# Routed tiles in a two-layer mixture-of-experts kernel: slot numbers inverted by one-hot products and rows gathered per tile

## The chip, the cores and the metric

The kernel runs on one core of a Trainium2 chip. The metric is the device time of one execution in microseconds. Before the change the median of three runs is 392.36 us (391.69 to 393.56). A core has five engines that work side by side, each through its own list of instructions in order: TensorE (PE, products; PEld loads their weights), VectorE (DVE), ScalarE (ACT), GpSimd (POOL) and SyncE (SP, which here only issues DMAs). They wait for one another by semaphores. SBUF is the memory on the core, PSUM the banks into which TensorE writes; DMA engines move data between these and DRAM.

## The reference

`x` has 4 x 256 rows of 256 elements. Four blocks follow one another, each on the layer normalisation of `x`, each added to `x` with a gate:

```python
x = x + jnp.tanh(g_xattn[0]) * _L0_xattn_ref(_layernorm(x, axis=-1), ctx_2048)
x = x + jnp.tanh(g_ffn[0]) * _L0_ffn_ref(_layernorm(x, axis=-1), ...)
x = x + jnp.tanh(g_xattn[1]) * _L1_xattn_ref(_layernorm(x, axis=-1), ctx_2048, ctx_2048)
x = x + jnp.tanh(g_ffn[1]) * _L1_ffn_ref(_layernorm(x, axis=-1), ...)
```

The first block is a product with quantised operands, the third an attention with 8 heads of 32 channels in each of the 4 batches. The second and fourth are mixtures of experts, and the change is in these:

```python
shared = jax.nn.silu(x @ sw1.T) * (x @ sw3.T) @ sw2.T            # layer 0, H = 341
logits = x @ wr.T
probs = jax.nn.softmax(logits, axis=-1)
top_p, top_i = jax.lax.top_k(probs, K)                           # K = 2 of E = 8 experts
top_p = top_p / jnp.sum(top_p, axis=-1, keepdims=True)
...
return shared + jnp.einsum('bsed,bse->bsd', eo, gates)
```

Each row goes through a shared expert and through two of eight routed ones, chosen by its own scores; the two results are weighted with the row's gates and added. In layer 1 the hidden size is 224, a bias is added to the scores for the choice alone, the gates are not normalised, and they multiply the routed input instead of the output.

## The kernel before

**Tiles.** The 1024 rows are 8 tiles of 128 rows (NT = 8). There are 2048 (row, expert) pairs. In each layer the pairs are sorted by expert into slots, an expert's slots rounded up to whole tiles, so that each routed tile of 128 slots belongs to one expert. There are at most 24 routed tiles (ROUTED); with this data layer 0 has 20 and layer 1 has 18. A layer first works through the 8 shared tiles and then through the routed ones, in one pipeline with one step per tile: TensorE computes the two up products (`up`, line 784), ScalarE the silu of one (line 595), VectorE its product with the other (`hidden`, line 965 or 1251), TensorE transposes the result (`transpose_h`, line 793), VectorE copies it out of PSUM (line 1259), TensorE computes the down product (`down`, line 803), VectorE drains it (`drain_y`). A routed tile's input is transposed first (`transpose_x`, line 811).

**Routing.** At the head of a layer VectorE normalises the rows into `rows[0]`, ScalarE copies them into `rows[1]`, TensorE transposes them and computes the scores, VectorE takes the two best (`choose`), and TensorE ranks the pairs by two products with triangles of ones (lines 834 and 835). From the ranks VectorE computes a slot for every pair (`place`, lines 1186 to 1232), while TensorE waits with the hidden transposes of tiles 0 and 1. A row in memory has 258 elements: 256 values, the number of its pair and its gate. POOL then writes the 16 groups of 128 rows to their slots in DRAM (`xg`) with 16 indirect DMAs (`dispatch`, line 402), after VectorE's `slots_ready`. When all have landed SP loads the routed tiles from there, two ahead of TensorE (`load_slots`, line 299); POOL copies pair number and gate out of each (`keep_meta`, line 409). A tile's result goes to the row of its pair in `yd` by an indirect DMA of POOL (`scatter_back`, line 415). At the end of a layer SP loads `yd`, POOL adds a row's two results (line 439) and VectorE adds them to `x` (line 1316).

**Slot memory.** Slots that no pair takes must still hold a row number outside of the data, so the whole of `xg` is written before the scatters: POOL builds the pattern in the memory of W1 (`fill`), and SP stores it, 3.1 MB, to each layer's `xg` (lines 285 and 292).

**Order of the loads.** SP issues `ctx_t`, `x` and layer 0's shared weights, waits for the pattern, and issues its store, `ctx_n`, the four loads of layer 0's routed weights, and the second store. W1 can be loaded only after this; SP issues its nine loads between the slot loads of layer 0. ScalarE's own DMA queue carries five small loads from the start: the two gates, the bias, and the score weights `wr` of both layers. All five count on one semaphore, for which ScalarE waits ahead of the tanh of the gates (line 500); the square root of the first normalisation (line 506) stands behind it.

**Loops.** Number and experts of the routed tiles are known only on the chip. The engines run the steps in hardware loops whose body is a pair of tiles, with a branch for the pairs that may not exist (`each_pair`, line 256), and read the expert's place in the weights from `expert_at`.

The rows below also touch work of the two other blocks: in the first one VectorE's quantisation (line 965 at 34 us, on 1,024 elements) and TensorE's bf16 products (line 726), in the attention POOL's products that prepare the queries (line 459).

## Time and profile before

| | before |
|---|---|
| median of three runs | 392.36 us |
| the profiled execution's span | 390.5 us |
| PE busy, its weight loads | 286.9 us (73%), 202.5 us |
| DVE busy | 208.9 us (53%) |
| ACT busy | 132.9 us (34%) |
| POOL busy | 123.8 us (32%) |
| moved by DMA | 45.57 MB in 22,199 packets |
| share of the chain that ended last | PE 40%, DVE 18%, issue 14%, POOL 12%, DMA 8% |

The profile is one execution, recorded by the chip's profiler, and it has a page and a trace that answers questions. Busy time is an average over stages: in the first 45 us TensorE does little, in the two mixtures it is nearly always busy, and between them VectorE and ScalarE work on the attention. The chain of work that ended last follows the program back from its end: at each piece to what released it. "issue" in it is time in which an engine waited for nothing that the profile shows. q1 is SP's DMA queue, q10 ScalarE's, q0 POOL's. The times of the trace are counted from the span's start.

### The profile page before, as it was taken

How to read it: one execution, taken by the hardware profiler on the slowest of the kernel's cores; microseconds unless marked ns; L12 is line 12 of the kernel's file. 1: busy time of each engine (PE TensorE's matmuls, PEld its weight loads, DVE VectorE, ACT ScalarE, POOL GpSimd, SP SyncE). 2: the span in 40 equal slices, each digit the busy share in tenths (PEclk: the TensorE clock that was granted, in tenths of full speed). 3: DMA queues.
4: the chain of work that ended last, by engine and by line, in shares of the span. 5: the costliest groups of instructions: out<-in, count | busy, mean ns of one | idle time of the engine just before them, and what ended most of it. 6: DMA issues, size and time to landing. Idle time of an engine off the chain costs nothing.

```text
span 390.5 us, 6270 instructions
## 1 busy us (share of the span) xinstructions
PE 286.9 (73%) x1509; PEld 202.5 (52%) x1510; DVE 208.9 (53%) x577; ACT 132.9 (34%) x379; POOL 123.8 (32%) x172
## 2 busy tenths in 40 slices
PE   0002678898999999995585899977679199999800
PEld 0001545676777777773473577755345165666400
DVE  2799858432333433433599967766654034444414
ACT  1534766011222122211175667745602022223100
POOL 7063410672032223233503224000057303343333
PEclk9999999899999999998579999999989679999965
DMA  6999980223137775201600000000013212323155
GB/s 238 343 339 432 392 238 2 79 98 96 29 107 228 228 245 166 69 29 55 215 0 0 3 2 1 0 2 2 1 54 109 95 41 69 88 88 94 41 170 183
DMA packets 22199, 45.57 MB, mean 117 GB/s; under 512 B 3424, under 2 KB 15456, under 8 KB 21408
## 3 DMA queue, kind: packets, MB, share of 16 engines
q1 hardware_dynamic: 17840, 36.07, 28.1%
q0 software_dynamic: 3360, 9.21, 6.6%
q8 instruction: 10, 0.16, 0.2%
q10 hardware_dynamic: 976, 0.02, 0.1%
q14 instruction: 13, 0.11, 0.1%
HBM read 28.69 MB, written 16.60 MB: 116 GB/s over the span
## 4 chain that ended last, share of the span: by engine, by line
PE 40%; DVE 18%; issue 14%; POOL 12%; DMA 8%; ACT 4%; ACTq 1%; POOLq 0%; SPq 0%; DVEq 0%
PE bank L784 15%; PE bank L803 8%; POOL xg L402 7%; PE bank L891 4%; POOL yd L415 3%; DMA wr<-in_wr 3%; PE bank L905 2%; PE bank L811 2%; PE bank L793 2%; DVE x L1316 2%; DVE negmax L1339 2%; PE bank L919 2%; DMA tmp<-yd 2%; PE bank L753 1%; DMA tmp<-xg 1%
## 5 line engine op out<-in xcount | busy, mean ns | idle before, releaser
L784 PE MATMUL bank<-W,tmp 128*128 (+2 forms) x328 | 115.9, 491 | 1.2 <-DVE tmp L1251 1.2
L1259 DVE COPY tmp<-bank 128x384 f32<-128x384 f32 (+1 forms) x54 | 26.6, 493 | 100.7 <-PE bank L793 100.7
L784 PEld LDWEIGHTS bank<-W,tmp 128*128 128x128 f32 x328 | 60.6, 195 | 31.2 <-issue 13.6
L803 PE MATMUL bank<-W,tmp 128*128 (+1 forms) x272 | 69.9, 390 | 0.2 <-DVE tmp L1259 0.2
L415 POOL DMA_INDIRECT yd<-tmp,idx x38 | 36.6, 963 | 102.8 <-DVE tmp L1277 63.7
L803 PEld LDWEIGHTS bank<-W,tmp 128*128 128x128 f32 x272 | 48.8, 196 | 5.3 <-issue 0.6
L402 POOL DMA_INDIRECT xg<-rows,slot x32 | 31.0, 968 | 48.9 <-DVE slot L1232 39.7
L595 ACT ACTIVATE tmp<-bank 128x341 f32<-128x341 f32 (+1 forms) x36 | 15.6, 433 | 80.8 <-PE bank L784 80.8
L643 ACT ACTIVATE tmp<-bank,negmax 128x256 f32<-128x256 f32 x64 | 29.8, 472 | 18.8 <-DVE negmax L1339 18.6
L891 PE MATMUL bank<-ctx_n,W 128*128 (+1 forms) x128 | 35.1, 405 | 1.5 <-ACT W L674 1.4
L585 ACT ACTIVATE tmp<-bank 128x256 f32<-128x256 f32 x38 | 14.6, 384 | 50.4 <-PE bank L811 50.4
L793 PEld LDWEIGHTS bank<-ident,tmp 128*128 128x128 f32 x136 | 18.1, 143 | 25.0 <-issue 10.2
L793 PE MATMUL bank<-ident,tmp 128*128 128x128 f32 x136 | 24.4, 278 | 6.8 <-DVE tmp L965 6.5
L1339 DVE TENSOR_REDUCE negmax<-bank 128x2 f32<-128x512 f32 x32 | 21.6, 676 | 10.2 <-PE bank L891 10.2
L891 PEld LDWEIGHTS bank<-ctx_n,W 128*128 128x128 f32 x128 | 23.6, 202 | 5.7 <-ACT W L674 1.8
L905 PE MATMUL bank<-ident,tmp 128*128 128x128 f32 x128 | 19.7, 278 | 6.8 <-ACT xT L651 4.4
L811 PE MATMUL bank<-ident,tmp 128*128 128x128 f32 x76 | 15.5, 287 | 10.9 <-DMA tmp<-xg 9.4
L710 PE MATMUL bank<-ident,tmp 128*128 128x128 f32 x16 | 3.9, 424 | 25.0 <-DVE tmp L965 25.0
L905 PEld LDWEIGHTS bank<-ident,tmp 128*128 128x128 f32 x128 | 14.5, 140 | 14.2 <-ACT tmp L643 5.6
L697 PE MATMUL bank<-ident 128*128 128x128 f32 x74 | 13.6, 356 | 11.0 <-POOL tmp L439 8.3
L811 PEld LDWEIGHTS bank<-ident,tmp 128*128 128x128 f32 x76 | 10.1, 145 | 17.3 <-DMA tmp<-xg 11.4
L459 POOL TENSOR_TENSOR W<-rows,of_head 128x1024 f32<-128x1024 f32 x6 | 11.4, 1902 | 23.2 <-DVE rows L1022 12.4
(153 smaller groups left out, 369.3 us busy)
## 6 DMA issues: line engine op xcount, KB each, us to landing
W<-in_w SPq DMA_DIRECT2D x4, 2132.0 KB, 22.7
W<-in_w SPq DMA_DIRECT2D x9, 704.0 KB, 4.4
xg<-W SPq DMA_DIRECT2D x2, 3096.0 KB, 27.9
tmp<-xg SPq DMA_DIRECT2D x38, 129.0 KB, 2.1
tmp<-yd SPq DMA_DIRECT2D x16, 256.0 KB, 4.7
W<-in_w SPq DMA_DIRECT2D x1, 1066.0 KB, 10.5
ctx_t<-in_ctx_t SPq DMA_DIRECT2D x2, 512.0 KB, 5.9
x<-in_x SPq DMA_DIRECT2D x2, 512.0 KB, 8.1
```

The costliest lines, as they stand in the source:

```text
L402: g.indirect_dma_start(out=l.xg, out_offset=bass.IndirectOffsetOnAxis(ap=slot[:, k, i:i + 1], axis=0), in_=rows[k][:, i * ROW:(i + 1) * RO ...
L415: g.indirect_dma_start(out=l.yd, out_offset=bass.IndirectOffsetOnAxis(ap=idx[T.par][:, 0:1], axis=0), in_=yrow[T.par], in_offset=None).the ...
L595: s.activation(sU[T.par][:, 0:l.hidden], ps[2 * T.par][:, 0:l.hidden], ACT.Silu, scale=scale).then_inc(l.silu_done, 1)
L643: last = s.activation(probs[g.par][:, h, t, :], ps[h][:, t * S:(t + 1) * S], ACT.Exp, bias=negmax[g.par][:, h, t:t + 1], accum_out=expsum[ ...
L784: last = mm(ps[bank][:, 0:n], xTt[T.par][:, k, :], l.w[:, bass.ds(w + (k * l.per_kb + at), n)], start=(k == 0), stop=(k == KB - 1))
L793: last = tr(ps[5][:, c * P:(c + 1) * P], hbuf[T.par][:, c * P:(c + 1) * P], ident[:, :])
L803: last = mm(bank, hT[T.par][:, c, :], l.w[:, bass.ds(w + (l.down + c * D), D)], start=(c == 0), stop=(c == C - 1))
L811: last = tr(ps[4][:, k * P:(k + 1) * P], xg[T.par][:, k * P:(k + 1) * P], ident[:, :])
L891: last = mm(ps[h][:, t * S:(t + 1) * S], qs[g.par][:, h, t * P:(t + 1) * P], keys[:, bass.ds(g.t * S, S)], start=True, stop=True)
L905: last = tr(ps[4 + h % 2][:, k * S + t * P:k * S + (t + 1) * P], probs[g.par][:, h, t, k * P:(k + 1) * P], ident[:, :])
L1259: v.tensor_copy(hT[T.par][:, 0:l.chunks, :].rearrange("p c t -> p (c t)"), ps[5][:, 0:l.chunks * P]).then_inc(l.hT_ready, 1)
L1339: v.tensor_reduce(negmax[g.par][:, h, :], ps[h][:, :].rearrange("p (t s) -> p t s", t=2), AX.X, ALU.max, negate=True).then_inc(negmax_read ...
```

## The change

**What it does.** The slot memory, its pattern and the 16 scatters go. A routed tile is instead fetched with one gather by row number, for which the inverse of the slot list is needed: which pair is in slot p of tile j. That is computed with products on TensorE. VectorE makes two one-hot tables in bf16 from the slot of each of a partition's 16 pairs: `in_tile` (which of 24 tiles, 16 x 24 elements) and `where` (which of 128 places, 16 x 128). It spreads the pair's number, split into two bf16 parts, over `in_tile` (16 x 48), and POOL does so with the gate, split into three parts (16 x 72), both into `what`. `invert` (line 792) sums `where` transposed times `what` over the 16 pairs in one PSUM bank: 16 products of 128 x 120. VectorE reads from it the sum of the parts for each slot and makes `goes_to` (the pair's row in `yd`, or one outside of the data for an empty slot), `comes_from` (the row to gather) and `slot_gate`; its last step sets `slots_ready`.

Around this: POOL stores the normalised rows to DRAM in two DMAs (`store_rows`), splits the gates, then gathers tiles six ahead (AHEAD) and scatters the results as before. ScalarE's copies of the rows into `rows[1]` go; that memory holds the gathered tiles. W1's memory is free from the start, so SP issues the weights of both layers at the start. The loops become straight code: each step is written out, and pairs that may not exist stand in branches (`routed_pairs`). The drain of a routed tile no longer converts an index, as `goes_to` is there.

**SP's order at the start.** `W<-in_w 128x2132` are layer 0's shared weights, `128x4264 x4` its routed ones, `xg<-W` the stores of the pattern. Before:

```order
L276 DMA ctx_t<-in_ctx_t 128x1024 x2
L279 DMA x<-in_x 128x1024 x2
L282 DMA W<-in_w 128x2132
L285 DMA xg<-W 128x24x258
L286 DMA ctx_n<-in_ctx_n 128x2048
L288 DMA W<-in_w 128x4264 x4
L292 DMA xg<-W 128x24x258
L299 DMA tmp<-xg 128x258 x2
```

After (`128x1408` and `128x2816 x4` are layer 1's weights):

```order
L280 DMA ctx_t<-in_ctx_t 128x1024 x2
L283 DMA x<-in_x 128x1024 x2
L286 DMA W<-in_w 128x2132
L288 DMA W<-in_w 128x4264 x4
L290 DMA ctx_n<-in_ctx_n 128x2048
L291 DMA W<-in_w 128x1408
L293 DMA W<-in_w 128x2816 x4
L257 TENSOR_LOAD more_pairs
```

The four routed loads stand where the first store stood, ahead of `ctx_n`, and SP waits for nothing before them.

**TensorE's order at the head of layer 0.** In before, from the up products of the first two shared tiles (L784 x8) over the ranks to the first down product:

```order
L784 MATMUL bank<-W,tmp 128x341 x8
L834 MATMUL bank<-R,before 128x64
L835 MATMUL bank<-R,ones 128x64
L793 MATMUL bank<-ident,tmp 128x128 x3
L784 MATMUL bank<-W,tmp 128x341 x4
L793 MATMUL bank<-ident,tmp 128x128 x3
L803 MATMUL bank<-W,tmp 128x256 x3
```

The same stretch after (line 755 is `up`, 763 the hidden transposes, 772 `down`):

```order
L755 MATMUL bank<-W,tmp 128x341 x8
L826 MATMUL bank<-R,before 128x64
L827 MATMUL bank<-R,ones 128x64
L763 MATMUL bank<-ident,tmp 128x128 x3
L755 MATMUL bank<-W,tmp 128x341 x4
L792 MATMUL bank<-quant 128x120 x16
L763 MATMUL bank<-ident,tmp 128x128 x3
L772 MATMUL bank<-W,tmp 128x256 x3
```

The 16 products of the inversion stand between the up products of the third tile and the hidden transposes of tile 1.

**VectorE's order behind the ranks.** After the change, the end of its list up to the two comparisons that make `where` (`quant`); the rows above the last two replace a list of similar length that ended in `slot`:

```order
L1183 TENSOR_REDUCE rank<-R 128x16
L924 TENSOR_TENSOR rs<-rs 128x8
L1185 TENSOR_SCALAR more_pairs<-rs 128x1
L924 TENSOR_TENSOR R<-rs,R 128x128
L1190 TENSOR_SCALAR rank<-rank 128x16
L1191 TENSOR_SCALAR rank<-rank 128x16
L1193 TENSOR_REDUCE tile_of<-R 128x16
L1194 TENSOR_SCALAR more_pairs<-more_pairs 128x1
L924 TENSOR_TENSOR tile_of<-tile_of,rank 128x16
L924 TENSOR_TENSOR R<-iota_f,tile_of 128x384
L924 TENSOR_TENSOR quant<-place_no,rank 128x1024 x2
```

The last two rows, 384 and twice 1,024 elements per partition, are new.

The core of the diff:

```diff
             sp.dma_start(W0[:, E * H0:(E + 1) * H0], w_dram[0][:, E]).then_inc(l0.shared_in, 16)
-            sp.wait_ge(fill_built, 1)
-            slots0 = l0.xg.rearrange("(j p) c -> p j c", p=P)
-            sp.dma_start(slots0, fill).then_inc(l0.filled, 16)
-            sp.dma_start(ctx_n[:, :, :, :], A["ctx_n"]).then_inc(ctx_n_in, 16)
             for e0 in range(0, E, 2):
                 sp.dma_start(W0[:, e0 * H0:(e0 + 2) * H0].rearrange("p (e n) -> p e n", e=2),
                              w_dram[0][:, e0:e0 + 2]).then_inc(l0.routed_in, 16)
...
+            sp.dma_start(ctx_n[:, :, :, :], A["ctx_n"]).then_inc(ctx_n_in, 16)
             sp.dma_start(W1[:, E * H1:(E + 1) * H1], w_dram[1][:, E]).then_inc(l1.shared_in, 16)
...
+            for e0 in range(0, E, 2):
+                sp.dma_start(W1[:, e0 * H1:(e0 + 2) * H1].rearrange("p (e n) -> p e n", e=2),
+                             w_dram[1][:, e0:e0 + 2]).then_inc(l1.routed_in, 16)
...
+            def split_gates(l):
...
+                pool.wait_ge(l.gates_ready, 1)
+                steps.do(g.tensor_copy(part(0), gate[:, :]))
+                steps.do(g.tensor_tensor(gate_left[:, :], gate[:, :], part(0), ALU.subtract))
+                steps.do(g.tensor_copy(part(1), gate_left[:, :]))
+                steps.do(g.tensor_tensor(part(2), gate_left[:, :], part(1), ALU.subtract))
+                pool.wait_ge(l.tile_onehot, 1)
+                g.tensor_tensor(what[:, :, 2 * ROUTED:5 * ROUTED].rearrange("p m (c a) -> p m c a", c=3),
+                                in_tile.unsqueeze(2).to_broadcast([P, TOPK * NT, 3, ROUTED]),
+                                gate3[:, :, :].unsqueeze(3).to_broadcast([P, TOPK * NT, 3, ROUTED]), ALU.mult
+                                ).then_inc(l.gate_parts, 1)
+
+            def gather(l, t):
+
+                j = t - NT
+                if j >= AHEAD:
+                    pool.wait_ge(l.transposed, j - AHEAD + 1)
+                g.indirect_dma_start(out=xg[j % AHEAD], out_offset=None, in_=l.rows,
+                                     in_offset=bass.IndirectOffsetOnAxis(ap=comes_from[:, j:j + 1], axis=0)
+                                     ).then_inc(l.gathered[j % AHEAD], 16)
...
+                def invert():
+
+                    pe.wait_ge(l.id_parts, 1)
+                    pe.wait_ge(l.gate_parts, 1)
+                    for m in range(TOPK * NT):
+                        if m % NT == 0:
+                            pe.wait_ge(l.place_onehot, m // NT + 1)
+                        last = mm(ps[6][:, 3 * P:3 * P + PARTS * ROUTED], where[:, m, :], what[:, m, :],
+                                  start=(m == 0), stop=(m == TOPK * NT - 1))
+                    last.then_inc(l.slot_psum, 1)
...
+                    up(t + 1, after_t)
+                    if t == 1:
+                        invert()
+                    transpose_h(t)
+                    down(t - 1, before_t)
...
+                tt(in_tile, tile_no.unsqueeze(1).to_broadcast([P, TOPK * NT, ROUTED]),
+                   tile_of[:, :].unsqueeze(2).to_broadcast([P, TOPK * NT, ROUTED]), ALU.is_equal
+                   ).then_inc(l.tile_onehot, 1)
                 for k in range(TOPK):
...
+                    m = slice(k * NT, (k + 1) * NT)
+                    tt(where[:, m, :], place_no[:, :].unsqueeze(1).to_broadcast([P, NT, P]),
+                       rank[:, 0, m].unsqueeze(2).to_broadcast([P, NT, P]), ALU.is_equal
+                       ).then_inc(l.place_onehot, 1)
+                dve.wait_ge(l.tile_onehot, 1)
+                tt(what[:, :, 0:2 * ROUTED].rearrange("p m (c a) -> p m c a", c=2),
+                   in_tile.unsqueeze(2).to_broadcast([P, TOPK * NT, 2, ROUTED]),
+                   ids[:, :, :].unsqueeze(3).to_broadcast([P, TOPK * NT, 2, ROUTED]), ALU.mult).then_inc(l.id_parts, 1)
...
+                dve.wait_ge(l.slot_psum, 1)
+                found = ps[6][:, 3 * P:3 * P + PARTS * ROUTED].rearrange("p (c a) -> p a c", c=PARTS)
+                do(v.tensor_reduce(slot_sum[:, :], found[:, :, 0:2], AX.X, ALU.add))
+                mark(v.scalar_tensor_tensor(eid_f[:, :], slot_sum[:, :], 0.0, unused, ALU.is_equal, ALU.mult))
+                mark(v.tensor_reduce(slot_gate[:, :], found[:, :, 2:PARTS], AX.X, ALU.add))
                 settle()
...
+                do(v.scalar_tensor_tensor(goes_to[:, :], slot_sum[:, :], float(-P * TOPK), eid_f[:, :], ALU.add, ALU.add))
+                do(v.tensor_scalar(comes_from[:, :], goes_to[:, :], float(PAIRS - 1), None, ALU.min))
+                v.tensor_scalar(comes_from[:, :], comes_from[:, :], 1, None, ALU.logical_shift_right
+                                ).then_inc(l.slots_ready, 1)
```

## Rows read from the trace of the kernel before

**Rows 1.** The page's part 4: shares of the chain that ended last, by line.

```profile
PE bank L784 15%; PE bank L803 8%; POOL xg L402 7%; PE bank L891 4%; POOL yd L415 3%; DMA wr<-in_wr 3%; PE bank L905 2%; PE bank L811 2%; PE bank L793 2%; DVE x L1316 2%; DVE negmax L1339 2%; PE bank L919 2%; DMA tmp<-yd 2%; PE bank L753 1%; DMA tmp<-xg 1%
```

**Rows 2.** The chain in order of time: start us, us, what.

```profile
2.96 11.34 DMA wr<-in_wr
...
88.96 2.46 DMA xg<-rows,slot
```

**Rows 3.** Timeline of ACT: start us, us, engine, line, operation [idle before <-releaser].

```profile
14.33 0.20 ACT L500 ACTIVATE tg<-gates 128x4 f32<-128x4 f32 x1 [9.16 <-DMA wr<-in_wr]
```

**Rows 4.** DMA view, 9.5 to 11 us: queue, packets, MB, share of 16 engines.

```profile
q1 hardware_dynamic: 89, 0.66, 104.2%
q10 hardware_dynamic: 89, 0.00, 3.3%
```

**Rows 5.** DMA view, 11.5 to 14.3 us: all packets by size, and a queue.

```profile
DMA packets 1122, 1.00 MB, mean 357 GB/s; under 512 B 323, under 2 KB 1100, under 8 KB 1100
...
q10 hardware_dynamic: 309, 0.01, 6.2%
```

**Rows 6.** DMA view, 26 to 44 us, under the routed weights.

```profile
DMA packets 515, 7.80 MB, mean 433 GB/s; under 512 B 55, under 2 KB 55, under 8 KB 55
...
q1 hardware_dynamic: 515, 7.80, 101.5%
```

**Rows 7.** Timeline of PE in layer 0, tile 1's hidden transposes, first routed tile.

```profile
69.82 0.55 PE L793 MATMUL bank<-ident,tmp 128*128 128x128 f32 x3 [2.88 <-DVE tmp L965]
...
93.46 0.44 PE L811 MATMUL bank<-ident,tmp 128*128 128x128 f32 x2 [0.49 <-DMA tmp<-xg]
```

**Rows 8.** Timeline of PE in layer 1, the same places.

```profile
286.02 0.69 PE L793 MATMUL bank<-ident,tmp 128*128 128x128 f32 x2 [3.63 <-DVE tmp L965]
...
309.99 0.69 PE L811 MATMUL bank<-ident,tmp 128*128 128x128 f32 x2 [8.11 <-DMA tmp<-xg]
...
311.76 3.19 PE L784 MATMUL bank<-W,tmp 128*128 x4
...
316.98 1.67 PE L784 MATMUL bank<-W,tmp 128*128 x4
...
319.78 1.67 PE L784 MATMUL bank<-W,tmp 128*128 x4
```

**Rows 9.** Windows: length, busy us of PE PEld DVE ACT POOL, clock, DMA.

```profile
70.00:74.30 4.30, 4.30 (x13) 3.10 (x13) 1.46 (x3) 0.00 (x0) 3.38 (x4) 0.60 0.24 85
...
312.00:316.80 4.80, 4.80 (x11) 2.70 (x11) 0.78 (x2) 0.83 (x2) 0.37 (x2) 0.52 0.17 52
```

**Rows 10.** Timeline of DVE: the quantisation, and layer 1 behind the ranks.

```profile
34.46 2.48 DVE L965 TENSOR_TENSOR tmp<-tmp 128x1024 f32<-128x1024 f32 x2
...
280.70 0.22 DVE L1186 TENSOR_REDUCE rs<-bank 128x8 f32<-128x64 f32 x1 [0.45 <-PE bank L835]
...
283.36 0.35 DVE L965 TENSOR_TENSOR cmp<-rs,iota_f 128x192 f32<-128x192 f32 x1
```

**Rows 11.** Timeline of all engines, 206 to 212 us.

```profile
208.73 0.47 DVE L1316 SCALAR_TENSOR_TENSOR x<-tmp,tg,x 128x256 f32<-128x256 f32 x1
209.02 1.94 POOL L459 TENSOR_TENSOR W<-rows,of_head 128x1024 f32<-128x1024 f32 x1 [0.36 <-DVE rows L1022]
...
210.17 1.06 DVE L1316 SCALAR_TENSOR_TENSOR x<-tmp,tg,x 128x256 f32<-128x256 f32 x1
```

**Rows 12.** Timeline of PE: bf16 products of the first block.

```profile
39.66 1.89 PE L726 MATMUL bank<-quant 128*128 128x256 bf16 x8 [0.69 <-ACT quant L549]
...
44.02 0.61 PE L726 MATMUL bank<-quant 128*128 128x256 bf16 x4 [0.76 <-ACT quant L549]
```

**Rows 13.** POOL by line, 49 to 310 us: busy, mean ns | idle before.

```profile
L402 POOL DMA_INDIRECT xg<-rows,slot x32 | 31.0, 968 | 48.9 <-DVE slot L1232 39.7 <-issue 9.1
```

**Rows 14.** Timeline of PE in layer 1's loop, its first and last period.

```profile
323.55 1.72 PE L784 MATMUL bank<-W,tmp 128*128 x4
...
361.26 1.67 PE L784 MATMUL bank<-W,tmp 128*128 x4
```

More of the change, by code:

```diff
@@ L80, in __init__ @@
         self.q, self.r = q, r
-        self.t, self.half, self.par = q * 2 + r, q + r // 2, r % 2
-    def next(self, n):
-        return Tile(self.q, self.r + n)
+        self.t, self.par = q * 2 + r, r % 2
 class Layer:
-    def __init__(self, n, hidden, sem, weights, xg, yd, tg, gated_input):
-        self.n, self.hidden, self.w, self.xg, self.yd, self.tg = n, hidden, weights, xg, yd, tg
+    def __init__(self, n, hidden, sem, weights, rows, yd, tg, gated_input):
+        self.n, self.hidden, self.w, self.rows, self.yd, self.tg = n, hidden, weights, rows, yd, tg
         self.gated_input = gated_input
@@ L132, in build @@
         W1 = sb("W1", [P, (E + 1) * H1])
-        fill = W1[:, 0:ROUTED * ROW].rearrange("p (j c) -> p j c", c=ROW)
         x = sb("x", [P, NT, D])
-        rows = [sb(f"rows{k}", [P, NT * ROW]) for k in range(TOPK)]
-        row3 = [r[:, :].rearrange("p (i c) -> p i c", c=ROW) for r in rows]
+        rows = [sb(f"rows{k}", [P, NT * D]) for k in range(2)]
+        xn = rows[0][:, :].rearrange("p (i c) -> p i c", c=D)
+        xg = [rows[1][:, i * D:(i + 1) * D] for i in range(AHEAD)]
         xT = sb("xT", [P, KB, NT * P])
@@ L154, in build @@
         HP = 3 * P
-        xg = [carve(ROW) for _ in range(2)]
         xTt = [carve(KB * P).rearrange("p (k t) -> p k t", k=KB) for _ in range(2)]
@@ L207, in build @@
         ps = [ctx.enter_context(nc.psum_tensor(f"bank{i}", [P, 512], F32)) for i in range(8)]
[L210 removed]
+        xnd = [nc.dram_tensor(f"xn{n}", [B * S, D], F32, kind="Internal").ap() for n in range(2)]
         yd = [nc.dram_tensor(f"yd{n}", [PAIRS + SLOTS, D], F32, kind="Internal").ap() for n in range(2)]
@@ L254, in last_of, with routed_pairs, y_bank @@
             return eng.value_load(more_pairs[0:1, 0:1], min_val=0, max_val=MOST - FEWEST) + FEWEST
-        def each_pair(eng, first, last, body):
-            with eng.Fori(first, FEWEST) as q:
-                body(q)
-            with eng.Fori(FEWEST, USUAL) as q:
-                with eng.If(q < last):
-                    body(q)
-            with eng.If(last > USUAL):
-                with eng.Fori(USUAL, MOST) as q:
-                    with eng.If(q < last):
-                        body(q)
-        def y_bank(T, routed):
-            return ps[7 - T.par if routed else 7][:, 0:D]
+        def routed_pairs(eng, l, t, step, finish):
+            for n in range(t, 2 * FEWEST):
+                step(n)
+            last = last_of(eng, l)
+            for q in range(FEWEST, MOST + 1):
+                if q < MOST:
+                    with eng.If(last > q):
+                        step(2 * q)
+                        step(2 * q + 1)
+                with eng.If(last == q):
+                    finish(2 * q)
+        def y_bank(t):
+            return ps[7 - t % 2 if t >= NT else 7][:, 0:D]
         @block.sync
@@ L794, in transpose_h, with down @@
                     last.then_inc(l.hT_psum, 1)
-                def down(T, w, routed):
-                    pe.wait_ge(l.hT_ready, T.t + 1)
-                    first = isinstance(T.t, int) and T.t == NT
-                    at_least(pe, l.y_out, T.t - 1 if routed and not first else T.t)
-                    bank = y_bank(T, routed)
+                def down(t, w):
+                    pe.wait_ge(l.hT_ready, t + 1)
+                    at_least(pe, l.y_out, t - 1 if t > NT else t)
+                    bank = y_bank(t)
@@ L833, in mixture @@
+                up(1, shared)
                 pe.wait_ge(l.mask_ready, 1)
@@ L1193, in place @@
                 mark(v.tensor_tensor_scan(tab(13), keep[:, 0:E * NT], tab(12), 0.0, ALU.mult, ALU.add))
-                for k in range(TOPK):
-                    mark(v.tensor_reduce(row(5 + k), t3(10 + k), AX.X, ALU.add))
+                of_pair = v.tensor_reduce(gate[:, :], per_pair(10), AX.X, ALU.add)
+                if l.gated_input:
+                    of_pair.then_inc(l.gates_ready, 1)
+                else:
+                    mark(of_pair)
                 settle()
@@ new lines, in place @@
+                settle()
+                with nc.allow_low_precision(reason="whole numbers below 1024, exact in either type"):
+                    mark(v.tensor_reduce(rank[:, 0, :], per_pair(17), AX.X, ALU.add))
+                mark(tt(row(11), row(10), row(9), ALU.subtract))
+                mark(v.tensor_scalar(more_pairs[:, :], row(10)[:, E - 1:E], float(NT - 1 - 2 * FEWEST), None, ALU.add))
+                settle()
+                mark(tt(R[:, 10:12, :].rearrange("p k (i e) -> p (k i) e", e=E),
+                        row(11).unsqueeze(1).to_broadcast([P, TOPK * NT, E]),
+                        both.rearrange("p k (i e) -> p (k i) e", e=E), ALU.mult))
```

483 lines of the change are left out of this document (200 added, 283 removed).

## The prediction

> **What bounds the kernel now.** I read the page first, then the chain in order of time, then each stage that the change touches. By the chain's shares [rows 1] POOL's scatters of line 402 carry 7% of the span, and one small load, `wr`, carries 3%. In order of time the chain begins with that load [rows 2]: the reader should see that it alone is the path for 11.34 us, and that the next DMA on the path comes only at 88.96. ScalarE waits for it ahead of tanh at 14.33 [rows 3]; the square root on which VectorE's first normalisation hangs, and with it all that follows, stands behind tanh in ScalarE's order. So whatever delays `wr` delays the whole kernel, one for one.
>
> Later there are two routing stages, one in each layer, and in each TensorE has two gaps. The first is while VectorE computes slots: TensorE restarts with the hidden transposes of tile 1, at 69.82 in layer 0 [rows 7] and 286.02 in layer 1 [rows 8]. The second is at the first routed tile: in layer 0 it is 0.49 us [rows 7], because the eight shared tiles nearly cover the 16 scatters; in layer 1 the shared tiles are shorter, and TensorE idles 8.11 us [rows 8], after which its granted clock is 0.52 of full speed, near the lower of its two levels [rows 9]. The second gap of layer 1 is what the change can take away. The first gaps are what it can lengthen.
>
> **The start: the fill goes, the weights move up.** The fill itself cost the path nothing (POOL's memory set lies in its idle time, SP only issues). But SP's queue now has the four 2,132 KB weight loads right behind the shared weights, where the fill stood (the SP order in the section on the change). Three views tell what that does to `wr`. In 9.5 to 11 us, under the shared weights, SP's queue (q1) and ScalarE's queue of small loads (q10) moved 89 packets each [rows 4]: the engines serve the two queues one packet each in turn. From 11.5 to 14.3 us q10 moved the last 309 of its packets; of all packets in that time only 22 were above 8 KB, the rest of q1's were fill rows of about 1 KB [rows 5], and behind short packets the small ones go fast. The loads that now stand there have long ones: in 26 to 44 us there are 460 packets above 8 KB in 18 us of 16 engines at 101.5%, so 18 x 16 x 1.015 / 460 = 0.635 us each [rows 6]. Of the 309, some 22 still pair with shared weights; 287 / 16 = 18 per engine must each wait for a long packet, 18 x 0.635 = 11.4 us. From about 11.9 that ends at 23.3, and one more round for the last engine gives 24.0. Tanh moves from 14.33 to about 24.0: **+9.7 us**, and nothing behind it was waiting for something else. Bounds within this reading: +8.7 (18 rounds without the last one, and 11.6 as their start) to +12.5 (22 rounds from 12.9).
>
> The Trainium skill speaks against one for one: in "DMA: Bandwidth & Descriptors", Queues, rings and completion order, an engine drains a whole packet, typically 9 to 17 descriptors, from one queue before it switches. By that figure the 18 left would go in two turns behind 9 to 17 long ones each; `wr` would land at 23 to 34 us, an estimate, and the time would be 402 to 412. The 89 to 89 of this trace does not agree with it.
>
> **The inversion, and who waits for it.** VectorE's new list, from the ranks to the one-hot of tiles, is about as long as the old one was to `slot`: ten groups, each waiting for the one before, of small operations, with 64 elements at 0.22, 128 at about 0.29 (halfway to 0.35 at 192), and one of 384 at 0.55 [rows 10]. I count 4.4 us in layer 1, from 280.70 to 285.1; layer 0 has a reciprocal and a product more, 0.2. POOL's four short steps that split the gates run beside it; I add 0.4.
>
> Then come, on VectorE, two comparisons of 1,024 elements (2.48, as the pair in [rows 10]) and a product of 768 (0.95 by the same rate), and on POOL a product of 16 x 72 = 1,152. POOL's 1,024-element product takes 1.94 [rows 11], so this one, with an operand more to spread, about 2.3. Do they overlap? In the trace such things do not: while POOL's product of 209.02 ran, VectorE's operation L1316, which reads two tiles of SBUF, took 1.06 instead of the 0.47 of just before, and ended only after it [rows 11]. So the four follow one another: 2.48 + 0.95 + 2.3 = 5.7 us. Overlapped it would be 3.4, and POOL's short steps free: 2.7 less.
>
> TensorE then runs 16 bf16 products with 120 columns. The nearest rows have 256 columns: eight in 1.89 us, 0.236 each, and later four in 0.61, 0.15 each [rows 12]. Bounds: half of 0.15 for half the columns, 1.2 for 16, and 0.236, 3.8; I take 16 x 0.15 = 2.4, since the engine comes from an idle stretch. In the Trainium skill, "TensorE: Matmul & The Clock Gate", Back-to-back issue gap, pairs of load and product with 128 columns sustain about 81 ns; that would make 1.3 us, an estimate, and the total 2.2 us less over both layers.
>
> So the hidden transposes of tile 1 restart at 285.1 + 0.4 + 5.7 + 2.4 = 293.6 in layer 1, 7.6 later than now, and about as much later in layer 0. They stand behind the inversion in TensorE's order (in the section on the change), and the rest of the layer behind them. A part comes back: after such a restart the clock is at 0.60 for some 4 us [rows 9], and the inversion now spends 2.4 of them, which saves the tiles about 1.0. Net **+6.6 in each layer** (overlapped and with the 1.2 us products, +2.7; with 3.8 and nothing back, +9.0).
>
> VectorE's last six short steps (some 1.4 us) end at 295.0. A scatter lands 2.46 us after its issue [rows 2]; a gather like it, with about 1 us of POOL ahead, is there at 298.5, some ten before the first routed tile can want it. So both second gaps vanish: layer 0 gets back **-0.5**; layer 1 gets back 8.11 and the slow first tile, 316.98 - 311.76 = 5.22 against 319.78 - 316.98 = 2.80 [rows 8], 2.4 more: **-10.5**.
>
> **The unrolled loops.** In layer 1 the entry of the loop takes 323.55 - 319.78 = 3.77, and the 13 periods to 361.26 average 2.90 [rows 14], against 2.80 ahead of it: 0.97 + 13 x 0.10 = 2.3 us that TensorE's sequencer spends on the loop. Straight code still has a register load and some branches at its end; I take **-1.5** (0 to -2.3). Layer 0's tiles are longer and cover theirs.
>
> **At nothing.** ScalarE's eight row copies go: their next user, VectorE, is still choosing then. POOL's row stores lie in its idle time, 39.7 us in two waits [rows 13]; if their issue held up VectorE's normalisation, it would cost about one issue, 0.97, per layer. POOL's gather and scatter, 2 x (0.97 + 0.30, by 9.1 us in 30 gaps) = 2.5 per tile [rows 13], stay under the 2.80 period.
>
> **Sum:** 9.7 + 2 x 6.6 - 0.5 - 10.5 - 1.5 = +10.4 on a span of 390.5, so 400.9. The median, 392.36, lies 1.9 above the span: 402.8.
>
> **The rivals.**
> - *The small loads are not held* (not slower). Place: ScalarE's DMA queue from 11.5 us. If long packets let small ones through, `wr` lands near 14.3 as now and the first term is 0: 393.1, and 385 with the cheap ends of the inversion. It is faster only if `wr` lands by about 13 or 14 and VectorE and POOL overlap; each microsecond later costs one. For it: the 89 packets show turns under packets of 8 KB, none under 17 KB. Against it: they show them exactly.
> - *VectorE and POOL overlap*: 2 x 2.7 less, 397.4. Against it the lengthened L1316; for it, no row has these types or a comparison.
> - *A queue keeps an engine for several packets.* 512 long packets in four loads are 8 per engine and load, 8 x 0.635 = 5.1 us a turn; 18 small ones at 8 a turn want three, 15.2 us, to 27.1: 405.9. The Trainium skill's rule above is of this kind. Against it, again 89 to 89.
> - *POOL becomes layer 1's bound.* If a gather holds POOL for over 1.23 us, it and a scatter exceed 2.80; at 1.6 the period is 3.17, and 17 tiles give 6.3 us: 409.1. No gather is in this trace.
>
> **How the numbers follow.** Chances: forecast 0.54, small loads not held 0.20, overlap 0.16, long turns 0.04, POOL bound 0.06. The range takes in the forecast's bounds (up to 410.4 with 12.5 at the start and 9.0 in each layer) and leaves out the lower half of the first rival and the tips of the others: 392 to 410. About 0.5%, 2 us, is what a measurement of this kernel can tell from no change. The first rival gives 0.08 faster, 0.06 same, 0.06 slower; overlap 0.01, 0.02, 0.13; the others 0.01, 0.01, 0.62: faster 0.10, same 0.09, slower 0.81.
>
> **What would show it.** Right: tanh near 24; packets of 17 KB on q1 while q10 drains; VectorE's comparisons or POOL's product well over 2 us; tile 1's hidden transposes 7 to 8 us further from the ranks; no TensorE gap at the first routed tile. Wrong, first of all: `wr` landing as before.

## The result and the profile after

The changed kernel takes 397.88 us (median of four runs, 397.08 to 400.2), the kernel before 392.93 beside it; the ratio is 1.0135, 95% interval 1.0098 to 1.0172. It is slower by 5 us, as forecast in sign; forecast were 402.8 us, with 392 to 410 as range. The profiled execution has a span of 395.7 us against 390.5: 5.2 more, where the sum gave 10.4.

The chain that ended last, by line, on the page of the changed kernel:

```profile
PE bank L755 17%; PE bank L772 10%; DMA wr<-in_wr 5%; POOL yd L396 5%; PE bank L850 5%; PE bank L864 3%; DVE quant L924 3%; PE bank L763 2%; POOL rows L388 2%; DMA tmp<-yd 2%; PE bank L878 2%; DVE negmax L1316 2%; DVE R L924 1%; DVE rows L981 1%; DVE x L1293 1%
```

Against [rows 1], the 16 scatters are gone from it, `wr` has grown from 3% to 5%, and VectorE's work on the tables (`quant`: the comparisons and the product) is new with 3%. The start, in ScalarE's timeline:

```profile
23.82 0.20 ACT L479 ACTIVATE tg<-gates 128x4 f32<-128x4 f32 x1 [18.68 <-DMA wr<-in_wr]
```

and in the DMA view of 16 to 18 and of 18 to 20 us (queue, packets, MB, share of 16 engines):

```profile
q1 hardware_dynamic: 67, 0.89, 104.2%
q10 hardware_dynamic: 67, 0.00, 1.9%
...
q1 hardware_dynamic: 51, 0.85, 99.6%
q10 hardware_dynamic: 51, 0.00, 1.4%
```

Against [rows 3], tanh starts 9.49 us later. Ahead of it the two queues move as many packets each, 67 and 67, 51 and 51, as in [rows 4], and the same holds for 12 to 14 (66 each) and 14 to 16 (48 each); but now a packet of q1 has 13 to 17 KB (0.89 MB / 67, 0.85 / 51).

The head of layer 0, on all engines:

```profile
77.64 0.56 DVE L924 TENSOR_TENSOR R<-iota_f,tile_of 128x384 bf16<-128x384 f32 x1
78.11 4.28 DVE L924 TENSOR_TENSOR quant<-place_no,rank 128x1024 bf16<-128x1024 bf16 x2
78.34 2.97 POOL L378 TENSOR_TENSOR quant<-R,gate 128x1152 bf16<-128x1152 bf16 x1 [1.05 <-DVE R L924]
82.31 0.94 DVE L924 TENSOR_TENSOR quant<-R,ids 128x768 bf16<-128x768 bf16 x1
...
83.31 1.78 PE L792 MATMUL bank<-quant 128*128 128x120 bf16 x16 [6.98 <-DVE quant L924]
...
84.89 0.85 PE L763 MATMUL bank<-ident,tmp 128*128 128x128 f32 x3
```

The two comparisons apart (shortest, median and longest in ns, first and last start):

```profile
L924 DVE TENSOR_TENSOR quant<-place_no,rank x2: 1218/2180/3143, 78.1 to 79.2; 128x1024 bf16<-128x1024 bf16 x2
```

The first took 1.22 us, the second, with POOL's product beside it, 3.14. TensorE waits 6.98 us for VectorE, runs the inversion, and then the hidden transposes of tile 1, which in [rows 7] started at 69.82. In layer 1 the same rows of TensorE, and the first routed tile:

```profile
304.62 1.78 PE L792 MATMUL bank<-quant 128*128 128x120 bf16 x16 [7.70 <-DVE quant L924]
306.20 0.64 PE L763 MATMUL bank<-ident,tmp 128*128 128x128 f32 x2
...
320.76 0.38 PE L781 MATMUL bank<-ident,rows 128*128 128x128 f32 x2
...
324.68 0.38 PE L781 MATMUL bank<-ident,rows 128*128 128x128 f32 x2
```

The transposes of the first routed tile (line 781) wait for nothing, where [rows 8] has 8.11 us, and the third follows 3.92 us after the first. With the same places of before, the two spans can be laid side by side:

| place | before, us | after, us | later by |
|---|---|---|---|
| ScalarE's tanh | 14.33 | 23.82 | 9.49 |
| VectorE's first operation behind the ranks, layer 0 | 64.06 | 73.60 | 9.54 |
| TensorE's hidden transposes of tile 1 | 69.82 | 84.89 | 15.07 |
| transposes of the first routed tile | 93.46 | 108.09 | 14.63 |
| transposes of the last routed tile | 169.39 | 183.81 | 14.42 |
| POOL's first sum of pairs | 188.00 | 203.31 | 15.31 |
| first operation behind the ranks, layer 1 | 280.70 | 295.24 | 14.54 |
| hidden transposes of tile 1 | 286.02 | 306.20 | 20.18 |
| transposes of the first routed tile | 309.99 | 320.76 | 10.77 |
| transposes of the third routed tile | 316.76 | 324.68 | 7.92 |
| transposes of the last routed tile | 361.05 | 366.93 | 5.88 |
| end of TensorE's products | 370.52 | 374.78 | 4.26 |
| end | 390.5 | 395.7 | 5.2 |

The start loses 9.5 us, each inversion 5.6; layer 1 gets 15.9 back between tile 1 and the end of TensorE's products, layer 0 next to nothing.

### The profile page after: what moved, and what is told of

Read it like the earlier page. It is cut to its first block, busy times and chain, and to the rows that moved or that the text cites. A ratio compares the mean times of both kernels' runs of the same rounds, so it can differ in the third digit from the quotient of the medians.

```text
span 395.7 us, 5558 instructions
## 1 busy us (share of the span) xinstructions
PE 284.1 (72%) x1541; PEld 204.6 (52%) x1541; DVE 216.8 (55%) x554; ACT 127.9 (32%) x363; POOL 129.8 (33%) x154
## 3 DMA queue, kind: packets, MB, share of 16 engines
q1 hardware_dynamic: 5616, 24.70, 15.9%
## 4 chain that ended last, share of the span: by engine, by line
PE 44%; DVE 20%; issue 12%; DMA 9%; POOL 8%; ACT 3%; ACTq 1%; SPq 0%; POOLq 0%; DVEq 0%
PE bank L755 17%; PE bank L772 10%; DMA wr<-in_wr 5%; POOL yd L396 5%; PE bank L850 5%; PE bank L864 3%; DVE quant L924 3%; PE bank L763 2%; POOL rows L388 2%; DMA tmp<-yd 2%; PE bank L878 2%; DVE negmax L1316 2%; DVE R L924 1%; DVE rows L981 1%; DVE x L1293 1%
## 5 line engine op out<-in xcount | busy, mean ns | idle before, releaser
L755 PE MATMUL bank<-W,tmp 128*128 (+2 forms) x328 | 113.0, 481 | 0.0
L755 PEld LDWEIGHTS bank<-W,tmp 128*128 128x128 f32 x328 | 59.4, 191 | 28.4 <-issue 10.8
L772 PE MATMUL bank<-W,tmp 128*128 (+1 forms) x272 | 69.0, 387 | 0.0
L396 POOL DMA_INDIRECT yd<-tmp,goes_to x38 | 37.5, 986 | 76.5 <-DVE tmp L1268 53.1
L772 PEld LDWEIGHTS bank<-W,tmp 128*128 128x128 f32 x272 | 48.8, 195 | 4.7
L388 POOL DMA_INDIRECT rows<-xn,comes_from x38 | 36.7, 966 | 41.9 <-issue 23.4
L675 PE MATMUL bank<-ident,tmp 128*128 128x128 f32 x16 | 3.9, 424 | 34.8 <-DVE tmp L924 34.8
L1316 DVE TENSOR_REDUCE negmax<-bank 128x2 f32<-128x512 f32 x32 | 21.6, 676 | 9.8 <-PE bank L850 9.7
L763 PEld LDWEIGHTS bank<-ident,tmp 128*128 128x128 f32 x136 | 18.2, 144 | 16.4 <-issue 9.7
L864 PE MATMUL bank<-ident,tmp 128*128 128x128 f32 x128 | 19.7, 278 | 6.8 <-ACT xT L616 4.4
L763 PE MATMUL bank<-ident,tmp 128*128 128x128 f32 x136 | 24.3, 278 | 0.0
L864 PEld LDWEIGHTS bank<-ident,tmp 128*128 128x128 f32 x128 | 14.5, 140 | 14.1 <-ACT tmp L608 5.6
L675 PEld LDWEIGHTS bank<-ident,tmp 128*128 128x128 f32 x16 | 3.3, 227 | 35.0 <-DVE tmp L924 34.9
L662 PEld LDWEIGHTS bank<-ident 128*128 128x128 f32 x74 | 12.0, 187 | 13.4 <-POOL tmp L421 10.3
```

Source lines behind the costliest of these rows:

```text
L388: g.indirect_dma_start(out=xg[j % AHEAD], out_offset=None, in_=l.rows, in_offset=bass.IndirectOffsetOnAxis(ap=comes_from[:, j:j + 1], axis ...
L396: g.indirect_dma_start(out=l.yd, out_offset=bass.IndirectOffsetOnAxis(ap=goes_to[:, j:j + 1], axis=0), in_=yrow[t % 2], in_offset=None).th ...
L662: tr(ps[0][:, 0:P], ident[:, :], ident[:, :])
L755: last = mm(ps[bank][:, 0:n], xTt[par][:, k, :], cols(w, k * l.per_kb + at, n), start=(k == 0), stop=(k == KB - 1))
L763: last = tr(ps[5][:, c * P:(c + 1) * P], hbuf[t % 2][:, c * P:(c + 1) * P], ident[:, :])
L772: last = mm(bank, hT[t % 2][:, c, :], cols(w, l.down + c * D, D), start=(c == 0), stop=(c == C - 1))
```

## The experiments

All times are medians beside runs of the kernel before (392.2 to 392.4 us in these).

**The start, undone.** SP waits for the small loads before the routed weights:

```diff
             sp.dma_start(W0[:, E * H0:(E + 1) * H0], w_dram[0][:, E]).then_inc(l0.shared_in, 16)
+            sp.wait_ge(small_in, 5 * 16)
             for e0 in range(0, E, 2):
```

> The changed kernel, with SP waiting for the five small loads before it issues layer 0's routed weights. Theory (the small loads stand behind 17 KB packets, one for one on the path): tanh starts at 12.5 to 14.5 us instead of 23.82, everything behind it moves up by as much, about 388 us (9.5 less than 397.9). Rival (the late tanh is only partly on the path, or the later weights and ctx_n take the gain back at the mixtures): 392 to 398 us with a TensorE wait for the weights of layer 0 that is not there now.

Measured: 388.11 us, ratio 0.9877 (0.9833 to 0.9920). Tanh:

```profile
14.07 0.20 ACT L480 ACTIVATE tg<-gates 128x4 f32<-128x4 f32 x1 [8.85 <-DMA wr<-in_wr]
```

Of the 9.75 us gained on the start (23.82 - 14.07), all arrive at the end (397.88 - 388.11 = 9.8). Without its start the change is 1.2% faster than the kernel before.

**The start alone, in the kernel before.**

```diff
             sp.dma_start(W0[:, E * H0:(E + 1) * H0], w_dram[0][:, E]).then_inc(l0.shared_in, 16)
+            for e0 in range(0, E, 2):
+                sp.dma_start(W0[:, e0 * H0:(e0 + 2) * H0].rearrange("p (e n) -> p e n", e=2),
+                             w_dram[0][:, e0:e0 + 2]).then_inc(l0.routed_in, 16)
             sp.wait_ge(fill_built, 1)
```

> The kernel before, with the four routed weight loads of layer 0 alone moved up to right behind the shared weights; the fill and all else stay. Theory: tanh at about 23.8 us instead of 14.33 and 402 us (9.5 more than 392.4), all of it at the start. Rival (the absence of the fill or POOL's new tables delay the changed kernel's start): tanh at about 14 and 392 to 393 us.

Measured: 401.97 us, ratio 1.0234 (1.0187 to 1.0281), and tanh as in the changed kernel:

```profile
23.84 0.20 ACT L500 ACTIVATE tg<-gates 128x4 f32<-128x4 f32 x1 [18.79 <-DMA wr<-in_wr]
```

The four loads in their new place are the whole loss of the start; neither the missing fill nor the new tables have a part in it.

**Shorter packets.**

```diff
-            for e0 in range(0, E, 2):
-                sp.dma_start(W0[:, e0 * H0:(e0 + 2) * H0].rearrange("p (e n) -> p e n", e=2),
-                             w_dram[0][:, e0:e0 + 2]).then_inc(l0.routed_in, 16)
+            for e0 in range(E):
+                sp.dma_start(W0[:, e0 * H0:(e0 + 1) * H0], w_dram[0][:, e0]).then_inc(l0.routed_in, 16)
```

> The changed kernel, with layer 0's routed weights in eight loads of one expert (8.5 KB packets) instead of four of two (17 KB). Theory (one packet of each queue in turn, so the wait goes with the length of a packet): the 18 rounds cost 0.32 us each instead of 0.635, tanh at 17.5 to 18.5 us, about 392 us. Rival (a turn is a number of bytes or a time, whatever the packet): tanh stays at 23 to 24 us, 398 us.

Measured: 393.21 us, ratio 1.0020 (0.9995 to 1.0045). Tanh, and the two queues from 12 to 18.5 us:

```profile
18.77 0.20 ACT L478 ACTIVATE tg<-gates 128x4 f32<-128x4 f32 x1 [13.66 <-DMA wr<-in_wr]
...
q1 hardware_dynamic: 357, 2.70, 99.5%
q10 hardware_dynamic: 298, 0.01, 2.7%
```

From 12 to 14 and from 14 to 16 us the two queues move as many packets each, 107 and 107, 112 and 112; ScalarE's queue runs out ahead of the end of the window shown. A packet has half the bytes, and the wait is half: tanh is 0.3 us past the stated 17.5 to 18.5, and 5 us ahead of the changed kernel's. What a small packet waits for is a number of long ones, whatever their length.

**Does POOL's product stop VectorE?** The gates' product goes to VectorE, behind its own:

```diff
+                dve.wait_ge(l.gate_parts, 1)
+                tt(what[:, :, 2 * ROUTED:5 * ROUTED].rearrange("p m (c a) -> p m c a", c=3),
+                   in_tile.unsqueeze(2).to_broadcast([P, TOPK * NT, 3, ROUTED]),
+                   gate3[:, :, :].unsqueeze(3).to_broadcast([P, TOPK * NT, 3, ROUTED]), ALU.mult).then_inc(l.id_parts, 1)
```

> The changed kernel, with the product of gates and one-hots on VectorE behind its own product, instead of on POOL. Theory (POOL's product stops VectorE's second comparison for 1.9 us, so the two engines follow one another): both comparisons take 1.22 us, the gates' product about 1.43, the stretch from the first comparison to the inversion 4.9 us instead of 5.2; 0.3 to 0.4 less per layer, about 397.2 us. Rival (the second comparison takes 3.1 us for a reason of its own, and POOL ran beside it): the stretch is 6.6 us, 1.4 more per layer, about 400.7 us.

Measured: 396.84 us, ratio 1.0101 (1.0065 to 1.0137). The same rows as above, in layer 0:

```profile
78.16 2.35 DVE L918 TENSOR_TENSOR quant<-place_no,rank 128x1024 bf16<-128x1024 bf16 x2
80.43 0.95 DVE L918 TENSOR_TENSOR quant<-R,ids 128x768 bf16<-128x768 bf16 x1
81.30 1.35 DVE L918 TENSOR_TENSOR quant<-R,gate 128x1152 bf16<-128x1152 bf16 x1
...
82.71 1.78 PE L786 MATMUL bank<-quant 128*128 128x120 bf16 x16 [6.32 <-DVE quant L918]
```

The comparisons take 2.35 us together instead of 4.28, and from the first of them to the inversion it is 4.55 us instead of 5.20, 0.65 less (0.3 to 0.4 expected); in layer 1 it is 4.54 instead of 5.20. The second engine brought nothing: VectorE alone does the four pieces sooner. The intervals of the two ratios overlap (1.0065 to 1.0137 and 1.0098 to 1.0172), so it is the rows that decide this, not the time.

**Loops as straight code, in the kernel before.** The loops over the shared tiles also become Python ranges, and SP's loops stay:

```diff
-            with eng.Fori(first, FEWEST) as q:
+            for q in range(first, FEWEST):
                 body(q)
-            with eng.Fori(FEWEST, USUAL) as q:
-                with eng.If(q < last):
+            for q in range(FEWEST, MOST):
+                with eng.If(last > q):
                     body(q)
```

> The kernel before, with the hardware loops of the mixtures on TensorE, VectorE and ScalarE written out as straight code (pairs that may not exist in branches); scatters, slot loads and SP's loops stay. Theory (from the traces of before and after: in layer 1 from the first to the last transposed routed tile 2.5 us less beside the slow first tile, and 1.6 less to the end of TensorE's work): about 4 us less, 388.4. Rival A (the size in the prediction): 1.5 less, 390.9. Rival B (the shorter routed stretch comes of the gathers and of the copies that went, not of the loops): no change, 392.4.

Measured: 389.54 us, ratio 0.9924 (0.9898 to 0.9950), 2.7 us less, between the theory and rival A and away from rival B. In layer 1, the transposes of the third and of the last routed tile and the last products, before and then here:

```profile
316.76 0.38 PE L811 MATMUL bank<-ident,tmp 128*128 128x128 f32 x2
...
361.05 0.38 PE L811 MATMUL bank<-ident,tmp 128*128 128x128 f32 x2
...
368.61 1.91 PE L803 MATMUL bank<-W,tmp 128*128 x8
```

```profile
318.07 0.50 PE L807 MATMUL bank<-ident,tmp 128*128 128x128 f32 x2
...
360.79 0.38 PE L807 MATMUL bank<-ident,tmp 128*128 128x128 f32 x2
...
367.78 1.91 PE L799 MATMUL bank<-W,tmp 128*128 x8
```

From the third to the last tile it is 44.29 us before, 42.72 here and 42.25 in the changed kernel, from there to the end of the products 9.47, 8.90 and 7.85. Straight code on these three engines is worth 1.57 + 0.57 = 2.1 us in layer 1. The other 1.5 us that the changed kernel saves in this stretch (0.47 + 1.05) this run does not have. Most of the 1.05 can be placed: TensorE's up products of the last tile, in the kernel before, here, and in the changed kernel:

```profile
365.23 1.76 PE L784 MATMUL bank<-W,tmp 128*128 x4 [1.21 <-DVE tmp L1251]
```

```profile
364.36 1.77 PE L780 MATMUL bank<-W,tmp 128*128 x4 [0.59 <-DVE tmp L1247]
```

```profile
369.74 1.74 PE L755 MATMUL bank<-W,tmp 128*128 x4
```

Ahead of the last hidden transposes TensorE idles another 0.26 and 0.29 us, and in the changed kernel next to nothing. What TensorE waits for is not shown: the product of VectorE that the profile names ends 0.4 us ahead of the restart in this run, and the straight code here still computes the numbers of the last tiles from a register, where the changed kernel has them written out for each possible end. Neither was tried apart.

**Is the inversion's wait one of order or of work?** A version with the small loads held for as in the first run and the gates' product on VectorE; its placing list becomes a generator whose pieces stand between the shared tiles' operations, and TensorE inverts later, in step 4 of layer 0 and step 5 of layer 1 instead of step 1 (`INVERT_AT`):

```diff
-                hidden(0)
                 dve.wait_ge(l.ranked, 1)
...
+                yield 0.56
                 settle()
...
+                for cost in place(l):
+                    spent += cost
+                    while done < len(pieces) and done * share < spent:
+                        pieces[done]()
+                        done += 1
...
-                    if t == 1:
+                    if t == INVERT_AT[l.n][0]:
                         invert()
```

> The changed kernel with three edits: SP waits for the small loads ahead of layer 0's routed weights, the gates' product on VectorE, and VectorE's placing list spread between the shared tiles (the inversion in step 4 of layer 0 and step 5 of layer 1, instead of step 1). The first two alone give 388.1 - 0.9 = 387.2 us. Theory (the inversion costs 5.6 us per layer only because VectorE's list stands as one piece ahead of the shared tiles' work, while a gather needs the slots late): TensorE's wait for the hidden transposes of tile 1 goes, with the slow clock behind it; layer 0 gets back 7 to 9 us, layer 1 3 to 5 (VectorE is nearly full there), about 375 us. Rival (the work is VectorE's whatever its order, and stands at the first routed tile instead): a TensorE gap of 5 to 8 us there, 385 to 388 us.

Measured: 377.9 us, ratio 0.9640 (0.9606 to 0.9674); once more, for the run after next:

> The version with VectorE's list spread between the shared tiles once more, for comparison on the same chip: 377 to 378.5 us.

378.68 us, ratio 0.9617 (0.9583 to 0.9652). TensorE in layer 0, and then in layer 1:

```profile
78.58 1.00 PE L788 MATMUL bank<-quant 128*128 128x120 bf16 x16
88.91 0.38 PE L778 MATMUL bank<-ident,rows 128*128 128x128 f32 x2
...
276.38 0.43 PE L822 MATMUL bank<-R,before 128*128 128x64 f32 x2 [1.83 <-DVE R L920]
...
290.25 1.01 PE L788 MATMUL bank<-quant 128*128 128x120 bf16 x16
297.11 0.41 PE L778 MATMUL bank<-ident,rows 128*128 128x128 f32 x2 [2.16 <-DMA rows<-xn,comes_from]
```

The inversion no longer waits. From the first ranks' product to the first routed tile layer 1 takes 297.11 - 276.38 = 20.73 us instead of 320.76 - 294.54 = 26.22, and layer 0 88.91 - 62.98 = 25.93 instead of 108.09 - 72.90 = 35.19: 5.5 and 9.3 less, of which 0.65 each belongs to the gates' product. Of the waits of 6.98 and 7.70 us, 2.16 us is left, in layer 1, at the place that the rival named.

The second profile of this version repeats layer 0 (25.92 us) but not layer 1. The up products behind the ranks and the third routed tile's transposes, in the first profile, and the same with the first routed tile between them in the second:

```profile
277.10 1.67 PE L752 MATMUL bank<-W,tmp 128*128 128x448 f32 x4
...
302.84 0.38 PE L778 MATMUL bank<-ident,rows 128*128 128x128 f32 x2
```

```profile
276.78 3.16 PE L752 MATMUL bank<-W,tmp 128*128 128x448 f32 x4
...
298.51 0.41 PE L778 MATMUL bank<-ident,rows 128*128 128x128 f32 x2 [2.16 <-DMA rows<-xn,comes_from]
...
304.25 0.38 PE L778 MATMUL bank<-ident,rows 128*128 128x128 f32 x2
```

Those products run at a granted clock of 1.00 in the first and 0.50 in the second, where the ranks' product starts at 276.06, and the stretch to the first routed tile is 22.45 us. In both, the wait of 2.16 is followed by slow tiles: from the first routed tile to the third it is 5.7 us instead of 3.92, with a granted clock of 0.60 over 4.3 us where the changed kernel has 1.00. Counted to the third routed tile, layer 1 gains 30.14 - 26.46 = 3.7 us in one profile and 30.14 - 28.19 = 2.0 in the other, 0.65 of it the gates' product. So it was the order for all of layer 0; in layer 1 the order brings 1.3 to 3.0 us, where the theory had 3 to 5. The 1.8 us of the slow tiles, and in the second profile the 1.5 of the slow up products, are most of what the medians lie above the theory's 375; the second profile also takes 1.7 us more behind TensorE's last product than the first (23.13 and 21.44), and why is open.

**ScalarE drains the hidden transposes of the shared tiles**, on top of this (VectorE's pieces are also spread anew over what is left to it):

```diff
+                def drain_shared(t):
+                    act.wait_ge(l.hT_psum, t + 1)
+                    at_least(act, l.y_psum, t - 1)
+                    s.activation(hT[t % 2][:, 0:l.chunks, :].rearrange("p c t -> p (c t)"),
+                                 ps[5][:, 0:l.chunks * P], ACT.Copy).then_inc(l.hT_ready, 1)
```

> As the run before, and ScalarE copies the hidden transposes of the shared tiles out of PSUM instead of VectorE (0.41 to 0.55 us per tile). Theory (in layer 1 VectorE bounds the shared tiles once the list is spread): layer 1 gets another 2 us, layer 0 none, about 373 us. Rival (TensorE bounds them already): no change against the run before within 0.5 us.

Measured: 376.33 us, ratio 0.9595 (0.9543 to 0.9646), whose interval overlaps with that of the version without it. Its trace doesn't bear out the theory: in layer 1 it is 298.74 - 276.52 = 22.22 us from the ranks to the first routed tile, against 20.73 and 22.45 in the two profiles without the edit. Its up products behind the ranks take 3.19 us, at a granted clock of 0.51, as in the second of those, so the comparison is with 22.45: 0.2 us less, where 2 were expected. TensorE now waits 1.18 us for VectorE's list ahead of the inversion. Inconclusive, and hardly a gain in the place where one was expected.

**The small loads ahead of the shared weights too**, on the version with the list spread:

```diff
+            sp.wait_ge(small_in, 5 * 16)
             sp.dma_start(W0[:, E * H0:(E + 1) * H0], w_dram[0][:, E]).then_inc(l0.shared_in, 16)
-            sp.wait_ge(small_in, 5 * 16)
```

> The version with VectorE's list spread between the shared tiles, and SP waiting for the small loads already ahead of layer 0's shared weights (8.5 KB packets). Theory (packets of any length hold the small loads; VectorE's statistics, ready at 14.25 us, are next): tanh at 11 to 13 us instead of 14.07, the square root at 14.3 instead of 15.59, about 1.3 us less than the same version without it. Rival (the small loads' own 976 packets set their landing): tanh stays at 14 us, no change.

Measured: 373.54 us, ratio 0.9512 (0.9479 to 0.9545), the fastest of all. ScalarE's tanh and square root:

```profile
11.13 0.20 ACT L476 ACTIVATE tg<-gates 128x4 f32<-128x4 f32 x1 [6.02 <-DMA wr<-in_wr]
...
13.97 0.21 ACT L482 ACTIVATE small<-small 128x8 f32<-128x8 f32 x1 [1.34 <-DVE small L920]
```

Without the edit, on the same chip, these stand at 13.74 and 15.26. The square root gains 1.29 us and now waits for VectorE's statistics, as expected. The medians differ by 5.1 us; what the other 3.8 are is open. The two profiled spans, 374.8 and 377.5, differ by 2.7: by 1.7 up to the first routed tile of layer 1, and by 1.0 behind TensorE's last product, far from the edit. The mean granted clock of the executions is 0.944 to 0.954 with the edit and 0.939 to 0.949 without; whether that is part of it is not shown.

## Why the prediction was right, and which sizes were off

The measured 397.88 us lies nearer to the 397.4 of the rival in which VectorE and POOL overlap than to the forecast's 402.8. The time alone would speak for that rival; the rows and the run with the gates on VectorE speak against it. At the start and in the inversion the mechanisms are the forecast's; its sum was twice what was measured.

**The start** (forecast 9.7 us): 9.49, and the three runs on it show the cause as it was put: long packets ahead of small ones on the path, one packet of each queue in turn. The rival that the small loads are not held falls. So does that of long turns: the two queues are equal to the packet in each 2 us that were looked at, where turns of several packets would leave them apart. The Trainium skill's rule ("DMA: Bandwidth & Descriptors", Queues, rings and completion order), that an engine drains a packet of 9 to 17 descriptors before it switches, gave 23 to 34 us as an estimate; 23.82 lies at its lower edge, and the even counts do not agree with it if each 17 KB row is one descriptor.

**The inversion** (forecast 7.6 us gross and 6.6 net in each layer). This is the step that was too dear: tile 1's hidden transposes moved 5.5 and 5.6 us further from the ranks, where the sign to look for was 7 to 8. Net it is 5.6 in layer 0 (108.09 - 93.46 - 9.54 + 0.49 for the gap that went) and 4.3 in layer 1 (20.18 - 14.54 - 1.3, the last term explained below). Gross, layer 1's pieces beside the forecast are: VectorE's list, 295.24 to 299.42, 4.2 us (4.4); POOL's four short steps, wholly beside it (0.4 added); the four larger pieces, 299.42 to 304.62, 5.2 (5.7); TensorE's products to the next transposes, 1.6 (2.4). Together 2 us, in each layer. The mechanism was right: POOL's product and VectorE's comparison follow one another, as the L1316 of [rows 11] had suggested, and the rival that they overlap falls by the run with the gates on VectorE. POOL's product held VectorE for 3.14 - 1.22 = 1.9 us, less than the 2.3 taken for it.

The credit of 1.0 for the clock was 1.3 in layer 1 (shared tiles from tile 1 on: 309.99 - 286.02 - 8.11 = 15.86 us before, 320.76 - 306.20 = 14.56 after) and none in layer 0. There the view by windows has the granted clock at 0.50 for 3.1 us behind the inversion:

```profile
84.90:88.00 3.10, 3.10 (x11) 2.65 (x10) 2.05 (x8) 0.00 (x0) 0.05 (x1) 0.50 0.00 0
88.00:92.40 4.40, 4.40 (x19) 3.19 (x19) 1.46 (x3) 0.76 (x2) 3.49 (x4) 0.91 0.24 69
```

where [rows 9] has 0.60 for the first 4.3 us. Half of full speed is the lower of the two levels, 1.2 GHz; after the longer wait it lasted through the inversion and for 3 us beyond. This credit differs between executions of the same code: with the start undone it is 0.5 us in each layer (97.75 - 75.13 = 22.62 us against 93.46 - 69.82 - 0.49 = 23.15 before, and 312.44 - 297.08 = 15.36 against 15.86), with the same 5.5 and 5.6 us gross.

**The second gaps** (forecast -0.5 and -10.5): -0.5, and in layer 1 -8.11 for the gap and 7.92 - 10.77 = -2.85 for the slow first tiles (-2.4 forecast). Both gaps are gone, as stated.

**The loops** (forecast -1.5, between 0 and -2.3): from layer 1's third routed tile to the end of its products the time lost 2.04 + 1.62 = 3.66 us. The run with straight code gives the loops 1.57 for entry and periods, the size forecast, and 0.57 for the loop's end, which lies behind [rows 14] and was in no term. The 1.5 us that are left were not foreseen; 1.05 of them lie behind the transposes of the last routed tile, most in waits of TensorE that the changed kernel does not have, and their cause is open.

**At nothing.** POOL did not become the bound, and that rival falls; its gathers on the page:

```profile
L388 POOL DMA_INDIRECT rows<-xn,comes_from x38 | 36.7, 966 | 41.9 <-issue 23.4
```

966 ns each, next to the 968 of the scatters in [rows 13]. The row stores and the copies that went show nothing ahead of layer 0's ranks: the shift is 9.49 us at tanh and 9.54 there. Not foreseen: 0.9 us lost at the end of layer 0, where one scatter landed 4.4 us after its issue and VectorE's next drain waited 3.17 us for it, 0.9 lost behind the last product, 0.8 won in the attention, 0.2 in layer 0's routed tiles. No run was made on these.

Together: 9.54 + 5.58 + 4.34 - 0.49 - 10.96 - 3.66 + 0.85 = 5.20. The sum was 5 us too high: 3.3 of it is the inversion (13.2 forecast, 9.9 measured), 2.2 the stretch put down to the loops, and the small pieces go both ways.

## What to carry to other kernels

Loads that an engine waits for at the start should be in before long-packet loads are let onto the same DMA engines; the price is the number of small packets per engine times the length of the long ones, and one wait on the issuing engine takes it away. When a slow data path (16 scatters) gives way to a quick one (a gather), work that had to be early need not be early any more: with the loads held the change brought 392.4 to 388.1 us, and most of the gain came when the list that computes slots was also spread between the tiles that hide it (377.9 and 378.7 in two runs, and 373.5 with the loads held earlier). And a second engine for half of a job is worth trying only where the two don't exclude each other.

## What the runs showed of the hardware that was not expected

- POOL's product of 1,152 bf16 elements held up a comparison on VectorE with both operands in SBUF for all of its own length (3.14 us instead of 1.22). The Trainium skill states this as an exclusive lock between a VectorE instruction with two SBUF inputs and a GpSimd one that reads SBUF ("SBUF — State Buffer", Who interferes with whom); the rows agree. In the other order POOL waited: its product shows 2.97 us, about 1 of which lies under the first comparison.
- The 16 bf16 products of 120 columns took 1.78 us at a granted clock of 0.50 and 1.00 us at 1.00, 0.063 us each. The Trainium skill's 81 ns for pairs with 128 columns ("TensorE: Matmul & The Clock Gate", Back-to-back issue gap) lies above the latter; the rows decide.
- VectorE's comparisons in bf16 took 1.18 us per 1,024 elements, next to the 1.24 of the float products in [rows 10]: the shorter type brought next to nothing with these operands.
